# A four-layer graph network: node degrees inverted as columns before they are spread over the partitions, statistics of x taken in other tiles

## What was changed

The minimum, maximum and reciprocal of the degrees, and the factor 1/2048, move from the spread 128x1250 rows to the 125x10 columns, so that what is split, turned and spread is the inverse degree, or zero for a node without edges. The largest degree is reduced per partition, turned to a row of 125 in an unused part of the same PSUM bank, and reduced there, after `deg_row_out`. The flag `big_set` comes with the copy of the spread rows. The row `pos_b`, 1 where a node has edges, is made from the inverse degrees after block 1. The statistics of x are taken in turns 2 to 5 (3, 3, 2 and 2 tiles) in place of turns 1 to 5 (2 each), and the wait for x moves from turn 1 to turn 2.

```diff
--- before.py
+++ after.py
@@ -36,6 +36,7 @@
 EPS, KEPS = 1e-5, 1e-6
 NEG = -1e30
 HS = 2048.0
+MOST_DEG = 32768.0
 SCALED = 1.0 / (HS * 512.0)
 EXACT16 = 2048.0
 TINY = 1e-30
@@ -940,11 +941,10 @@
             start = 0
             dve.wait_ge(S["consts_set"], 4)
             for t in range(TILES):
-                if t == 1:
+                if t == 2:
                     dve.wait_ge(S["x_in"], 32)
-                if 1 <= t <= HEAD_HALF:
-                    x_stats(2 * t - 2)
-                    s = x_stats(2 * t - 1)
+                for i in {2: (0, 1, 2), 3: (3, 4, 5), 4: (6, 7), 5: (8, 9)}.get(t, ()):
+                    s = x_stats(i)
                 if t == HEAD_HALF:
                     done(s)
                 if t == HEAD_HALF + 1:
@@ -1058,18 +1058,21 @@
             for t in range(TILES):
                 lower_part(0, t)
             dve.wait_ge(S["counts_f32"], TILES)
-            split_cols(dve, done, parts[0:ROWS, :, :], split_rest[0:ROWS, :], deg_col[0:ROWS, :]).then_inc(S["deg_split"], 1)
+            deg, over, has = deg_col[0:ROWS, :], lift[0:ROWS, 0, :], lift[0:ROWS, 1, :]
+            done(dve.tensor_reduce(mcol[0:ROWS, 0:1], deg, AX, ALU.max))
+            done(ts(over, deg, 1.0, None, ALU.max))
+            done(ts(has, deg, 1.0, 1.0 / HS, ALU.min, ALU.mult))
+            done(dve.reciprocal(over, over))
+            done(tt(has, has, over, ALU.mult))
+            split_cols(dve, done, parts[0:ROWS, :, :], split_rest[0:ROWS, :], has).then_inc(S["deg_split"], 1)
             done(ts(mask[0:ROWS, TILES - 1, :], cnt_f[(TILES - 1) % 3][0:ROWS, :], 0.0, BARRED, ALU.is_equal, ALU.mult))
+            dve.wait_ge(S["deg_row_out"], 1)
+            most = mcol[0:1, 1:2]
+            done(dve.tensor_reduce(most, psS[0][0:1, 256:256 + ROWS], AX, ALU.max))
+            done(ts(most, most, EXACT16, None, ALU.is_gt))
+            done(dve.tensor_copy(bounds_i[:, 2 * TILES + 1:2 * TILES + 2], most))
             dve.wait_ge(S["deg_wide"], 1)
-            done(blocks_out(dve.tensor_copy, pos_b, psW[1], 128))
-            most = mcol[0:1, 0:1]
-            done(dve.tensor_reduce(most, pos_b[0:1, :], AX, ALU.max))
-            done(ts(most, most, EXACT16, None, ALU.is_gt))
-            dve.tensor_copy(bounds_i[:, 2 * TILES + 1:2 * TILES + 2], most).then_inc(S["big_set"], 1)
-            done(ts(rdeg_b, pos_b, 1.0, None, ALU.max))
-            done(dve.reciprocal(rdeg_b, rdeg_b))
-            done(ts(rdeg_b, rdeg_b, 1.0 / HS, None, ALU.mult))
-            done(ts(pos_b, pos_b, 1.0, None, ALU.min))
+            blocks_out(dve.tensor_copy, rdeg_b, psW[1], 128).then_inc(S["big_set"], 1)
             dve.wait_ge(S["big_set"], 1)
             big = has_big_count(dve)
             for k in range(KD):
@@ -1078,6 +1081,8 @@
                 if k == 0:
                     for t in range(TILES):
                         turned_tile(0, t)
+                if k == 1:
+                    done(ts(pos_b, rdeg_b, MOST_DEG * HS, 1.0, ALU.mult, ALU.min))
             dve.wait_ge(S["vec_in"], 16 * 10)
             bn_over_nodes(yT, lambda f: dve.wait_ge(S["y_out"], f + 1), ga0_c, be0_c, scl, shf).then_inc(S["y_stats"], 1)
             add_back(0, True)
@@ -1466,6 +1471,7 @@
 
                 pe.wait_ge(S["consts_set"], 5)
                 pe.wait_ge(S["deg_split"], 1)
+                turn(psS[0][0:1, 256:256 + ROWS], mcol[0:ROWS, 0:1], ROWS)
                 turn_parts(psS[0], parts[0:ROWS, :, :]).then_inc(S["deg_turned"], 1)
                 pe.wait_ge(S["deg_row_out"], 1)
                 spread(psW[1], row_sb[:, :], S["deg_wide"])
```

## What the kernel has to compute

```python
def _L0_gnn_ref(x, edge_index, W_l, b_l, W_r, gamma, beta):
    ...
    agg = jax.ops.segment_sum(x[src], dst, num_segments=n)
    cnt = jax.ops.segment_sum(jnp.ones((src.shape[0],), x.dtype), dst, num_segments=n)
    mean_agg = agg / jnp.maximum(cnt, 1.0)[:, None]
    h = mean_agg @ W_l.T + b_l + x @ W_r.T
    ...
edge_index = jnp.stack([src, dst])
h = jnp.maximum(_layernorm(x, axis=-1), 0.0)
x = x + _L0_gnn_ref(h, edge_index, ...)
...
```

## Baseline

| | |
|---|---|
| median of 3 runs | 1238.27 us (1237.48 to 1239.95) |
| the profiled execution's own time | 1239.9 us |
| its span | 1238.2 us |
| mean granted TensorE clock | 0.958 |
| TensorE matmul (PE) busy | 1132.0 us, 91% |
| VectorE (DVE) busy | 914.5 us, 74% |
| ScalarE (ACT) busy | 716.0 us, 58% |
| GpSimd (POOL) busy | 64.5 us, 5% |

### Profiler output for the unedited kernel

The page is one execution under the profiler, slowest core; times in us unless marked ns, Lnnn a source line. Parts: engine busy times, 40 slices in busy tenths (PEclk is TensorE's granted clock), DMA queues, the critical chain, the costliest instruction groups (busy, mean ns, idle before and its releaser), DMA issues. The chain is left out here.

```text
span 1238.2 us, 16225 instructions
## 1 busy us (share of the span) xinstructions
PE 1132.0 (91%) x5959; PEld 714.8 (58%) x5959; DVE 914.5 (74%) x1652; ACT 716.0 (58%) x901; POOL 64.5 (5%) x117
## 2 busy tenths in 40 slices
PE   6999969996999977979999999969999999999996
PEld 4666635555785544434444444436557777777775
DVE  5999962017656697878899997865448888888885
ACT  2324846005548666058877877845137777777774
POOL 3000132000002100000000000000000000000000
PEclk9899989998999987979999999989999999999999
DMA  4000000003003000204111100000021001111002
GB/s 157 5 1 1 1 2 2 1 0 136 1 1 95 1 1 1 85 24 147 45 45 44 45 24 2 2 1 1 1 52 27 20 8 27 27 27 27 2 1 83
DMA packets 24771, 36.18 MB, mean 29 GB/s; under 512 B 11874, under 2 KB 13204, under 8 KB 24694
## 3 DMA queue, kind: packets, MB, share of 16 engines
q1 hardware_dynamic: 24694, 35.14, 9.4%
HBM read 26.03 MB, written 2.70 MB: 23 GB/s over the span
## 5 line engine op out<-in xcount | busy, mean ns | idle before, releaser
L62 PE MATMUL wide<-arena 125*125 125x512 bf16 (+5 forms) x2076 | 462.2, 372 | 16.3 <-DVE arena L962 7.5
L62 PEld LDWEIGHTS wide<-arena 125*125 125x125 bf16 (+5 forms) x2076 | 253.9, 131 | 197.9 <-issue 80.7
L1783 PE MATMUL wide<-arena 125*65 125x512 f32 (+1 forms) x480 | 182.3, 516 | 0.0
L1385 PE MATMUL wide<-ident,arena 125*125 125x125 f32 (+3 forms) x954 | 132.0, 286 | 11.6 <-ACT arena L618 4.2
L758 ACT ACTIVATE arena<-arena,b 125x1250 f32<-125x1250 f32 x80 | 106.7, 1336 | 60.1 <-PE wide L1783 55.8
L1278 DVE TENSOR_TENSOR arena<-wide,arena 125x1250 f32<-125x1250 f32 x80 | 116.7, 1459 | 31.2 <-PE wide L1773 31.1
L1385 PEld LDWEIGHTS wide<-ident,arena 125*125 125x125 f32 (+3 forms) x954 | 116.5, 187 | 21.8 <-issue 8.9
L841 ACT ACTIVATE arena<-wide 125x1000 f16<-125x1000 f32 x80 | 80.8, 1010 | 79.7 <-PE wide L1385 79.7
L1783 PEld LDWEIGHTS wide<-arena 125*65 125x65 f32 x480 | 63.4, 138 | 101.8 <-issue 95.4
L1344 DVE SCALAR_TENSOR_TENSOR arena<-wide,arena 125x1000 f16<-125x1000 f32 x80 | 95.9, 1199 | 33.6 <-ACT arena L841 33.6
L856 ACT ACTIVATE arena<-arena,neg_max,unit 125x1250 f32<-125x1250 f32 x80 | 114.3, 1429 | 5.7 <-DVE neg_max L1371 5.7
(11 more groups left out here) (255 smaller groups left out, 1260.1 us busy)
## 6 DMA issues: line engine op xcount, KB each, us to landing
arena<-rows_kept SPq DMA_DIRECT2D x16, 625.0 KB, 5.9
arena<-arena SPq DMA_DIRECT2D x40, 156.2 KB, 2.9
arena<-in_L_gnn_W SPq DMA_DIRECT2D x3, 1024.0 KB, 7.7
x_nm<-in_x SPq DMA_DIRECT2D x2, 1250.0 KB
out<-x_nm SPq DMA_DIRECT2D x1, 2187.5 KB
arena<-in_L_gnn_W_l SPq DMA_DIRECT2D x1, 1024.0 KB, 6.3
arena<-in_L_gnn_W_r SPq DMA_DIRECT2D x1, 1024.0 KB, 8.4
arena<-in_L_gnn_Wk SPq DMA_DIRECT2D x1, 1024.0 KB, 5.3
```

The lines of the kernel that those rows point to most:

```text
L62: mm = pe.matmul(ps[0:rows, lo:hi], lhsT, rhs[:, lo:hi], start=start, stop=stop, skip_group_check=True)
L1385: return pe.transpose(dst, src, ident[0:k, 0:k])
L1783: m = pe.matmul(psW[1][0:VA, lo:hi], v_gat[0:ROWS, t, h, :], ring[n % RINGS][0:ROWS, lo:hi], start=(t == 0), stop=(t == TILES - 1))
```

## On the chip

The edit saved 1.2% of the run time.

The changed kernel takes 1223.54 us (median of 4 runs, 1222.51 to 1225.17) against 1238.78 us (median of 4 runs of the kernel before, 1237.48 to 1239.95): a ratio of 0.9877, 95% interval 0.9862 to 0.9893, or 15.2 us less. The profiled execution has a span of 1220.8 us and took 1222.51 us itself.

The account below looks back on a forecast made before the run. VectorE was taken to set the pace in counting, and its queue to hold up TensorE at the start of the neighbour sum. 2.4 + 8.8 + 1.7 + 0.9 = 13.8 us off 1238.3 gave 1224.5 us, between 1220 and 1229.

Parts of the forecast that it names:

- The wait of 8.8 us goes whole: Start of the first layer's sum over neighbours: TensorE's 8.77 us standstill for VectorE's first turned tile vanishes, 8.8 us.
- the half clock behind it is worth 1.7 us: After that pause TensorE did 13 matmuls in 3.5 us, against 1.84 us at the later pace; another 1.7 us goes.
- the earlier flag 0.9 us: Flag letting the next block begin is set earlier; of TensorE's 1.05 us wait for ScalarE about 0.9 goes.
- The counting stage gives 2.4 us, between 1.8 and 3.1: While edges are counted, x is never waited for and statistics only move; between 1.8 and 3.1 us go, 2.4 taken.
- the upper bound of 3.1 us: Counting of edges: TensorE starts the second tile 3.10 us late, so at most 3.1 us go.
- the six one-hot buffers: Counting of edges: they let TensorE ride over later statistics, with VectorE staying the limit; a reason for taking 2.4 us.
- TensorE could be granted less clock later: Strongest counter-case: without pauses, a mean clock 0.012 lower than expected costs about 15 us, ending near 1240 us.
- the first stretch: Counting of edges: VectorE sets the pace, waits 1.77 us for x, then spends 1.29 us on two statistics.

## Review

### Why the prediction was right, and which term was too small

The forecast was 1224.5 us, between 1220 and 1229, by 13.8 us of gain; measured were 1223.54 us and 15.2 us. The main cause of the gain is that TensorE no longer waits in the second block of the sum over neighbours. There it needed VectorE to copy out a turned tile of x; VectorE came to that only after multiplying the first block by the inverse degrees, and to that only after four passes over 128x1250 degrees (0.81, 7.97, 1.76 and 1.58 us, the 7.97 for one reciprocal). With the inversion on 125x10 columns (0.22 us) the second block takes 15.18 us in place of 26.97, a gain of 11.79 us. Done alone, without the moved statistics, it made the kernel 11.6 us faster (ratio 0.9906, 0.9877 to 0.9934). Putting one wide reciprocal back into the changed kernel brought back a wait of 4.06 us and cost 6.0 us.

Point by point:

- **The wait of 8.8 us goes whole; the half clock behind it is worth 1.7 us; the earlier flag 0.9 us.** Together 11.4 us forecast, 11.79 measured in the second block: the wait of 8.77, 1.11 between the end of the first block and the first matmul of the second (1.27 before, 0.16 after), and a remainder of 1.91 for the half clock. In the three other profiles with such a wait this remainder was 1.70, 2.00 and 3.12 us, so a single price for it is rough. That the clock hangs on the pause was shown by the wide reciprocal put back: a granted clock of 1.00 ahead of the wait, 0.58 behind it, 1.00 again later, and 5.76 us lost for 4.06 us of waiting. The Trainium skill ("TensorE: Matmul & The Clock Gate", Part 1, What's actually happening) says that this clock has two levels, 1.2 and 2.4 GHz, and that inactivity brings the lower; the windows agree, with 0.50 where one lies inside a slow stretch.
- **The flag as such is worth little.** Setting it early, with the wide arithmetic left in place, gave a ratio of 0.9990 (0.9974 to 1.0006): TensorE began the second block sooner and still waited 7.71 us in it. That block was 2.08 us shorter, with a 1.44 us reduction gone from VectorE's queue as well; the whole time does not show it.
- **The counting stage gives 2.4 us, between 1.8 and 3.1.** This is the term that was mis-sized: by the ends of the count tiles it gave 3.43 us, and 3.6 us (ratio 0.9971, 0.9956 to 0.9985) with the statistics moved alone. Two steps failed, in opposite directions, and that they nearly cancel is luck. The first is the upper bound of 3.1 us, TensorE's late start in the second tile of counts, with VectorE taken as the limit of the whole stage. The prediction saw the slower pace behind that start and gave it no price. Behind the pause TensorE ran at half clock, needed about 1.04 us for a chunk of edges where VectorE needs 0.62, and became the limit itself until it had caught up. Removing the pause took 5.71 us from that tile. Its 16.81 us were 11.10 as in the changed kernel, 3.40 in which VectorE made no one-hot (1.77 of wait for x, and 1.63 until the next one-hot, which hold the two statistics), and a remainder of 2.31. With the wait for x alone put back the tile took 17.55 us: 11.10, 4.14 of VectorE's idle time, and again 2.31. That the remainder is the clock is argued from the four profiles with this pause: it was 2.31, 2.31, 2.06 and 1.31 us where the granted clock between 34 and 40 us was 0.57, 0.55, 0.60 and 0.72. The second step is that the six one-hot buffers would let TensorE ride over the later statistics. They did not: behind three statistics in a row TensorE waited 0.98 us, twice, and 2.28 of the 5.71 us came back in the later tiles.
- **A term that was not in the sum.** The first block took 1.59 us less, because the kernel before ran part of it at half clock (30 matmuls in 7.04 us, 5.50 after; the waits just ahead were 0.98 us and shorter). What TensorE did ahead of it is the same in both traces. Of the three kernels that keep the wide arithmetic, two lost clock there (the block took 19.05 us before and 18.28 with the statistics moved alone) and one did not (17.46 with only the flag moved); of the four with the degrees as columns none did (17.46 and 17.47). With one profile each that does not settle whether the change has a part in it. It is in the pair of profiles, whose spans differ by 17.4 us where the medians differ by 15.2. What sets it stays open.
- **TensorE could be granted less clock later.** It was not: the mean granted clock went from 0.958 to 0.967, and the stages behind the third block took 1035.6 us before and 1035.4 after. In this pair nothing was given back.

### What to carry to other kernels

Do per-row arithmetic where the values are still columns (10 elements per partition), and spread the result, above all for a reciprocal. Ask of each wide operation what else waits in the same engine's queue behind it: here the copy that TensorE needed did not use the degrees at all, and paid for them through queue order. No run put those copies ahead of the wide arithmetic and left the rest, which might give much of the gain for a smaller change. Price a pause of TensorE by the pause and the slow clock behind it (1.3 to 3.1 us in the profiles here), and check which engine is the limit while that clock lasts. The changed kernel still has such a pause: ahead of the sixth tile of counts VectorE waits for its own last statistics and TensorE stands still for 2.10 us, and that tile takes 15.29 us where the plain one took 11.10.

### What the runs showed of the hardware

- VectorE's reciprocal took 7.97 us for 1250 elements per partition, 6.4 ns each, where the maximum with a constant on the same rows took 0.81 us; for 10 elements it took 0.22 us. The Trainium skill ("VectorE: DVE Perf Modes", First, the fixed hardware budget) says that reciprocal is an iterative divide with repeats; that one such pass took ten times as long as the maximum agrees with it.
- The moment at which the first load of x is there, against the end of turn 0 (the first tile of counts), differed from profile to profile: the statistics that it releases began 1.04, 1.08 and 1.72 us behind that end, and VectorE had waited 1.77, 1.81 and 2.46 us.
- From the end of VectorE's wait for x to its next one-hot, with two statistics and the loads of the loop's bounds between, 1.63 us passed in three profiles; from the end of its wait for its own last statistics, with the loads alone, 1.61 us in the sixth tile of counts. So the 1.29 us of statistics in the first stretch seem to have cost nothing there; the run that kept the wait without them does not show the moment of x.
- A one-operand pass over 128x1250 took 1.76 and 1.58 us in the kernel before where it began while GpSimd was adding, and 0.81 us there, 0.80 in the changed kernel, where GpSimd added nothing. No run isolates this.
